# Expert copies with biases on GpSimd, packed output rows, wide-row zeroing and a reordered first layer

### What does this kernel compute?

```python
xn = layernorm(x)
expert, score = top_k(xn @ router + bias)
h = act(xn @ w1[expert] + b1[expert])      # 512, 2x512 gated, 2x256 gated
x = x + score * (h @ w2[expert] + b2[expert])
```

```python
D = exp(g_i - g_max_t); C = (q @ k.T) / sqrt(32) * D
out = (C @ v) / max(|C.sum()|, e); x = x + layernorm_per_head(out) * (1 + ln_weight)
```

### What does the change do?

Weights and biases of an expert lie in one row (`w1 | w2 | b1 | b2`, 1156, 1536 and 900 columns in `f0`, `f1`, `f3`), one GpSimd copy a tile moves it to a buffer of 8, and TensorE, ScalarE and VectorE read there. Outputs go to row `s * 128` of a short `slots_y`, which isn't zeroed; the routing computes a second list of slots for it. `slots_x` is zeroed from a tile of 2176 columns. In the mLSTM, VectorE computes the next arguments ahead of the output, and the last three steps of the output move to GpSimd.

```diff
-AHEAD = 4
+AHEAD = 8
...
-SLOTS = (E * NT + AHEAD * 2) * P
+SLOTS = (E * NT + E) * P
+MOST_TILES = MIX3.tiles
+ZERO_COLS = SLOTS // 8
...
                     weights.start_loads(engine)
-                    for slots in (slots_x, slots_y):
-                        engine.dma_start(slots.rearrange("(n p) d -> p n d", p=P),
-                                         zeros[:].unsqueeze(1).to_broadcast([P, SLOTS // P, D])).then_inc(Memory.zeroed, 16)
+                    engine.dma_start(slots_x.rearrange("(p n) d -> p (n d)", p=P).rearrange("p (r c) -> p r c", c=ZERO_COLS),
+                                     nil[:].unsqueeze(1).to_broadcast([P, SLOTS // ZERO_COLS, ZERO_COLS])).then_inc(Memory.zeroed, 16)
...
+            nc.gpsimd.memset(nil[:], 0.0).then_inc(nil_set, 1)
...
             def turn(b, j, now, before, ahead):
...
-                if now and not before:
+                if now and ahead:
                     arguments(b + 1, 1 - j)
                 if before:
-                    output(b - 1, lambda: arguments(b + 1, 1 - j) if ahead else None)
+                    output(b - 1)
...
+            def last_steps(b):
+                steps = Steps(pool, x_steps, b, 3)
+                steps.link(nc.gpsimd.tensor_tensor(h[:], h[:], rstd[:].unsqueeze(2).to_broadcast([P, TB * MH, MD]), ALU.mult))
+                flat = h[:].rearrange("p (t h) d -> p t (h d)", t=TB)
+                steps.link(nc.gpsimd.tensor_tensor(flat, flat, ln_scale[:].unsqueeze(1).to_broadcast([P, TB, D]), ALU.mult))
+                steps.link(nc.gpsimd.tensor_tensor(x[:, bass.ds(b * TB, TB), :], x[:, bass.ds(b * TB, TB), :], flat, ALU.add))
...
-                    first = sync.value_load(hold.start[0:1, bass.ds(s, 1)], min_val=0, max_val=SLOTS - P)
                     sync.wait_ge(y_ready, s + 1)
-                    sync.dma_start(slots_y[bass.ds(first, P), :], ys[:, r, :]).then_inc(row_out[r], 16)
+                    sync.dma_start(slots_y[bass.ds(s * P, P), :], ys[:, r, :]).then_inc(row_out[r], 16)
...
-                    need(pool, second_done, t - 1)
-                    nc.gpsimd.tensor_copy(w_now[:, b % 2, :], hold.w1[:, bass.ds(e * W, W)]).then_inc(w_ready, 1)
+                    need(pool, y_ready, t - AHEAD + 1)
+                    nc.gpsimd.tensor_copy(w_now[:, b, :], hold.w[:, bass.ds(e * mix.row, mix.row)]).then_inc(w_ready, 1)
...
-                    e = pe.value_load(hold.expert[0:1, bass.ds(t - 2, 1)], min_val=0, max_val=E - 1)
...
-                                                hold.w2[:, bass.ds(e * (HC * D) + c * D, D)],
+                                                w_now[:, (b - 2) % AHEAD, W + c * D:W + (c + 1) * D],
...
-            def keep_bias(s, b):
-                e = dve.value_load(hold.expert[0:1, bass.ds(s, 1)], min_val=0, max_val=E - 1)
-                need(dve, first_ready, s - 3)
-                nc.vector.tensor_copy(b_now[:, b, :], hold.b1[:, bass.ds(e * WC, WC)]).then_inc(b_ready, 1)
...
-                        e = dve.value_load(hold.expert[0:1, bass.ds(t - 3, 1)], min_val=0, max_val=E - 1)
```

More of the change, by code:

```diff
@@ L165, with mlstm_gates @@
 MSCALE = 1.0 / MD ** 0.5
-def mlstm_gates(nc, a, x, ident, xn_t, cols, later_loads):
+def mlstm_gates(nc, a, x, ident, xn_t, cols, nil, later_loads):
     g_col, e_col, neg_g_row = cols
@@ L214, in mlstm_gates @@
         row_out = mem.sem("row_out")
+        nil_set = mem.sem("nil_set")
         block = stack.enter_context(nc.Block())
@@ L310, in _ @@
             act.wait_ge(const_in, 48)
+            act.wait_ge(nil_set, 1)
             later_loads(act)
@@ L388, in mlstm_attention @@
         arg_steps = mem.sem("arg_steps")
+        x_steps = mem.sem("x_steps")
         block = stack.enter_context(nc.Block())
@@ L422, in _ @@
                     load(i * 2 + j, j)
+            sync.wait_ge(Memory.zeroed, 16)
         @block.gpsimd
@@ L426, in _ @@
             nc.gpsimd.memset(power[:], -0.5).then_inc(rstd_ready, 1)
+            pool.wait_ge(ones_set, 3)
             def queries(b, j):
@@ L432, in queries @@
                 nc.gpsimd.tensor_copy(q_t[:, j, :], xn_t[:, bass.ds(b * S, S)]).then_inc(q_ready, 1)
+            def last_steps(b):
[4 more added lines that the diff above has]
+                steps.link(nc.gpsimd.tensor_tensor(x[:, bass.ds(b * TB, TB), :], x[:, bass.ds(b * TB, TB), :], flat, ALU.add))
+                steps.close()
             def turn(b, j, now, before, ahead):
-                if ahead:
-                    queries(b + 1, 1 - j)
+                if now and (not isinstance(b, int) or b + 2 < B):
+                    queries(b + 2, j)
                 if before:
@@ L440, in turn @@
                     nc.gpsimd.tensor_tensor(rstd[:], var[:], power[:], ALU.pow).then_inc(rstd_ready, 1)
+                    pool.wait_ge(rstd_ready, b + 1)
+                    last_steps(b - 1)
             queries(0, 0)
+            queries(1, 1)
             turns(pool, turn)
@@ L472, in arguments, with output @@
                 steps.close()
-            def output(b, meanwhile):
-                steps = Steps(dve, steps_done, b, 13)
+            def output(b):
+                steps = Steps(dve, steps_done, b, 10)
                 steps.link(nc.vector.tensor_copy(e_now[:], e_col[:].rearrange("p t (h b) -> p t h b", b=B)[:, :, :, bass.ds(b, 1)]))
@@ L484, in output @@
                 steps.link(nc.vector.reciprocal(den[:], den[:]))
+                if not isinstance(b, int) or b > 0:
+                    dve.wait_ge(x_steps, b * 3)
                 nc.vector.tensor_tensor(h[:], o_ps[:, :, 0:MD], den[:].to_broadcast([P, TB * MH, MD]),
@@ L494, in output @@
                                         op0=ALU.mult, op1=ALU.add).then_inc(var_ready, 1)
[L495 to L500, removed]
                 steps.close()
@@ L587, in __init__ @@
         self.wide = 2 * h if gated else h
+        self.b1 = self.wide + h
+        self.b2 = self.b1 + self.wide // P
+        self.row = self.b2 + D if bias else self.b1
         tiles = k * NT + E - 1
@@ L626, in __init__ @@
         self.picked = mem.sbuf("route_picked", [P, K, TB, E])
-        self.slot = mem.sbuf("route_slot", [P, K, TB])
+        self.slot = mem.sbuf("route_slot", [P, K, NT])
+        self.slot_x = mem.sbuf("route_slot_x", [P, K, NT], U32)
+        self.skipped = mem.sbuf("route_skipped", [P, E])
+        self.skip = mem.sbuf("route_skip", [P, K, NT])
+        self.moved = mem.sbuf("route_moved", [P, K, NT, E])
         self.count = mem.sbuf("route_count", [P, E])
@@ L745, in choose @@
         for k in range(K):
-            r.step(nc.vector.tensor_tensor(self.chosen[:, now, k], self.columns(IOTA_E, E).unsqueeze(1).to_broadcast([P, TB, E]),
+            r.step(nc.vector.tensor_tensor(self.chosen[:, k, tiles, :], self.columns(IOTA_E, E).unsqueeze(1).to_broadcast([P, TB, E]),
                                            self.at[:, k, :].unsqueeze(2).to_broadcast([P, TB, E]), ALU.is_equal))
         r.settle()
-        both = self.chosen[:, now, 0]
+        both = self.chosen[:, 0, tiles, :]
         if K == 2:
             both = self.both[:, now]
-            r.link(nc.vector.tensor_tensor(both, self.chosen[:, now, 0], self.chosen[:, now, 1], ALU.add))
+            r.link(nc.vector.tensor_tensor(both, self.chosen[:, 0, tiles, :], self.chosen[:, 1, tiles, :], ALU.add))
         nc.vector.tensor_tensor(self.taken[:, now, 1, :], self.taken[:, now, 0, :], both[:, 0, :],
@@ L756, in seen @@
     def seen(self, c):
-        return self.both[:, c % 2] if self.mix.k == 2 else self.chosen[:, c % 2, 0]
+        return self.both[:, c % 2] if self.mix.k == 2 else self.chosen[:, 0, c * TB:(c + 1) * TB, :]
     def rank(self, pe, c):
@@ L769, in place @@
         nc, K, r = self.nc, self.mix.k, self.steps
+        tiles = slice(c * TB, (c + 1) * TB)
         dve.wait_ge(self.both_ready, c + 1)
@@ L784, in scatter @@
         if c == 0:
-            pool.wait_ge(Memory.zeroed, 32)
+            pool.wait_ge(Memory.zeroed, 16)
         for t in range(c * TB, (c + 1) * TB):
@@ L836, in tables @@
                                               in1=self.start[:], op0=ALU.mult, op1=ALU.add))
-        r.link(nc.vector.tensor_scalar(out=hold.start[:], in0=self.start[:], scalar1=0.0, scalar2=None, op0=ALU.max))
+        r.step(nc.vector.tensor_scalar(out=hold.start[:], in0=self.start[:], scalar1=0.0, scalar2=None, op0=ALU.max))
+        r.link(nc.vector.tensor_tensor(self.skipped[:], self.n_tiles[:], self.ends[:], ALU.subtract))
+        r.link(nc.vector.scalar_tensor_tensor(out=self.skipped[:], in0=self.skipped[:], scalar=float(P),
+                                              in1=self.columns(BASES, E), op0=ALU.mult, op1=ALU.add))
+        by_k = [P, self.mix.k * NT, E]
+        r.link(nc.vector.tensor_tensor(self.moved[:].rearrange("p k t e -> p (k t) e"),
+                                       self.chosen[:].rearrange("p k t e -> p (k t) e"),
```

(33 more changed lines are left out.)

46 lines of the change are left out of this document (16 added, 30 removed).

### What does the profiler show before the change?

One profiled execution on the slowest core, in us unless ns is written; L12 is line 12 of the kernel. 1 busy time (PEld: TensorE's weight loads), 2 busy tenths in 40 slices (PEclk: granted clock), 3 DMA queues, 4 the chain that ended last, 5 costly groups with the idle time before them and its releaser, 6 DMA issues. The chain is left out here.

```text
span 1501.0 us, 26509 instructions
## 1 busy us (share of the span) xinstructions
PE 1070.1 (71%) x7498; PEld 887.9 (59%) x7499; DVE 859.4 (57%) x3106; ACT 601.7 (40%) x1071; POOL 583.9 (39%) x751
## 2 busy tenths in 40 slices
PE   0416645947999966947999729999999877738740
PEld 0115634836788746936887407888877765526640
DVE  0236675437888553337998386777887215654432
ACT  0111101333666611233776436777777522213320
POOL 0101134224432034325442268677776501552226
PEclk9955555977999967977999969999999987768985
DMA  8940001151000001140000000000000003011112
GB/s 289 290 108 21 18 9 36 51 202 66 16 16 5 1 16 40 47 159 15 16 15 2 1 0 1 1 1 0 0 1 1 1 19 118 32 33 46 50 50 75
DMA packets 85561, 70.18 MB, mean 47 GB/s; under 512 B 16305, under 2 KB 81233, under 8 KB 83922
## 3 DMA queue, kind: packets, MB, share of 16 engines
q10 hardware_dynamic: 36880, 36.01, 7.3%
q1 hardware_dynamic: 44482, 24.52, 5.6%
q0 software_dynamic: 4096, 8.40, 1.9%
HBM read 39.95 MB, written 28.84 MB: 46 GB/s over the span
## 5 line engine op out<-in xcount | busy, mean ns | idle before, releaser
L1978 POOL TENSOR_SCALAR pk_ones_y<-pkw_iota,pk_y_t 128x128 f32<-128x128 f32 x256 | 228.7, 911 | 86.7 <-DVE pk_y_t L2147 73.0
L1670 ACT ACTIVATE h_p_t<-h_st_ps 128x512 f32<-128x512 f32 x256 | 148.3, 600 | 72.6 <-PE h_st_ps L1453 69.8
L1402 POOL CAST h_k_alone<-h_k_rows 32x512 fp32r<-32x512 f32 x128 | 78.3, 611 | 150.4 <-PE h_st_ps L1453 101.1
L1439 PE MATMUL h_sn_ps<-h_k_alone,h_q_rows 128*128 128x256 f32 x512 | 125.4, 331 | 9.2 <-DVE h_neg_max L1782 4.7
L1453 PE MATMUL h_st_ps<-h_q_less,h_k_alone 128*128 128x256 f32 x512 | 127.0, 332 | 2.0 <-ACT h_p_t L1670 1.9
L2018 PEld LDWEIGHTS pk_g_ps<-pk_by_token,pk_ones_y 128*128 128x128 f32 x1024 | 115.6, 192 | 0.4
L2018 PE MATMUL pk_g_ps<-pk_by_token,pk_ones_y 128*128 128x64 f32 x1024 | 115.2, 275 | 0.0
L1782 DVE CUSTOM_DVE_ANT_0 h_masked<-h_sn_ps,h_mask_q 128x256 f32<-128x256 f32 x256 | 96.1, 421 | 29.7 <-PE h_sn_ps L1439 24.9
L1439 PEld LDWEIGHTS h_sn_ps<-h_k_alone,h_q_rows 128*128 128x128 f32 x512 | 84.7, 203 | 31.0 <-DVE h_neg_max L1782 12.2
L2008 PE MATMUL pk_d_ps<-pk_xn_t,pkw_down 128*128 128x256 f32 x384 | 91.0, 394 | 14.2 <-ACT pk_acts L2046 14.2
L1453 PEld LDWEIGHTS h_st_ps<-h_q_less,h_k_alone 128*128 128x128 f32 x512 | 89.5, 193 | 8.2 <-ACT h_p_t L1670 3.7
(11 more groups left out here) (423 smaller groups left out, 2509.1 us busy)
## 6 DMA issues: line engine op xcount, KB each, us to landing
slots_x<-all_zeros ACTq DMA_DIRECT2D x1, 8704.0 KB, 41.6
slots_y<-all_zeros ACTq DMA_DIRECT2D x1, 8704.0 KB, 73.4
f_w<-in_f_w ACTq DMA_DIRECT2D x4, 2048.0 KB, 10.0
f_w<-in_f_w ACTq DMA_DIRECT2D x1, 4096.0 KB, 12.4
f3e_xs<-slots_x SPq DMA_DIRECT2D x40, 64.0 KB, 1.8
slots_y<-f3e_ys SPq DMA_DIRECT2D x40, 64.0 KB, 1.6
h_place<-in_heads_place SPq DMA_DIRECT2D x2, 1024.0 KB, 4.9
h_ctx_t<-in_ctx_t SPq DMA_DIRECT2D x16, 128.0 KB, 2.3
```

The source lines that it names most:

```text
L1402: last = nc.gpsimd.tensor_copy(k_alone[rows, c % 2, gp * 2:gp * 2 + 2, hh, :], k_rows[rows, gp * 2:gp * 2 + 2, :])
L1439: last = nc.tensor.matmul(sn_ps[n % 2][:, g, :], q_rows[:, c % 2, gp * 2 + g, qt * P:(qt + 1) * P], k_alone[:, c % 2, gp * 2 + g, hh, :], ...
L1670: nc.scalar.activation(p_t[:, n % 8], st_ps[n % 2][:], ACT.Exp, scale=hw.scale).then_inc(p_ready, 1)
L1978: last_one = nc.gpsimd.tensor_scalar(out=ones_y[:, j, 1, group, :], in0=iota[:], scalar1=y_t[:, 1, group:group + 1], scalar2=None, op0=ALU ...
```

### What were the times without the change?

| What | us |
|---|---|
| Median of 3 runs | 1503.3 (1500.77 to 1504.77) |
| The profiled execution's own time / its span | 1502.89 / 1501.0 |
| First transposition of the gates on TensorE starts | 53.13 |
| mLSTM attention, its first copy to the end of its last x update | 100.5 to 206.9 |
| `f0` weight copies, 24, first and last start, 613 ns each | 251.2, 305.1 |
| `f1` weight copies, 24, first and last start, 1040 ns each | 577.5, 642.5 |
| `f3` weight copies, 40, first and last start, 613 ns each | 1347.6, 1444.4 |
| `f1`, 577 to 653: TensorE busy of 76.0 | 70.0 |
| `f3`, 1347 to 1452: TensorE busy of 105.0 | 76.8 |

### What happened to the run time?

Change in run time: -6.2%.

The kernel after takes 1410.12 us, median of 4 runs (1409.35 to 1410.87), against 1504.03 (1500.77 to 1508.5, 4 runs): a ratio of 0.9381, 95% interval 0.9365 to 0.9397, or 93.9 us less. The profiled run of after took 1410.01 us, with a span of 1408.2.

What follows compares the result with a forecast made beforehand. ScalarE's hold at the start, the mLSTM's ring and SyncE's register reads in the experts were taken as the limits. Start -35, mLSTM -28, `f3` -26, `f0` -9 and routing +3 sum to -95: about 1408 us, range 1386 to 1430.

Steps and rivals of the forecast that it cites:

- Start, forecast -35: Kernel start: without the second zeroing the gates start near 16 us, not 53.1; 37 us off, less about 2.
- the zeroing itself ends later, behind them: Kernel start: the remaining zeroing ends after the gates; small transfers beside its long rows lose about 2 us.
- The rival, that long rows starve the small transfers: Start gains nothing, and GpSimd's copies over 3.5 us set every expert stage: about 1530 us; chance of slower 0.02.
- Its other half, GpSimd's copies of over 3.5 us: Expert stages: wider copies, register reads not overlapped and slowed by VectorE, exceed 3.5 us a tile and set every stage.
- mLSTM, forecast -28: mLSTM attention: turns fall from 12.8 to about 8.5 us; six full turns save 26 us, the tail about 2.
- the ring: mLSTM turn of 12.8 us: output 3.4, arguments 2.8, spread 1.0, output product 5.2; arguments ahead of output open it.
- the tail: End of the mLSTM: about 2 us saved; GpSimd takes the last steps in its idle time.
- `f3`, forecast -26: `f3` experts: without the store's register read on SyncE, a tile falls from 2.48 to 1.8 us; 26 us off.
- `f0`, forecast -9: `f0` experts: a tile falls from 2.34 us to TensorE's 1.95; 9 us off.
- `f1`, forecast 0: `f1` experts: bound by TensorE at 2.83 us a tile, which it keeps.
- The routing, forecast +3: Routing of the mixtures: six steps cost about 1 us a mixture, 3 us in all.

### Why was the prediction right or wrong?

The forecast went from 1503.3 us for the kernel before to 1408 us, range 1386 to 1430; 1410.1 was measured. The sum by the traces is -92.8 us against -95 forecast, but some of that closeness is luck: the gains of the start and of `f3` were 8.5 us larger than forecast, a cost of 3 us came to 1.3, and 13 us were lost where none or a gain was forecast.

The main cause of the measured outcome is that three limits went: ScalarE's hold behind a second zeroing (32.3 of the 39.0 us that the start gained; the other 6.8 came from the longer rows of the zeroing that is left), VectorE's wait for the output product in each turn of the mLSTM (22.8 us), and the pace of SyncE, which had two register reads to do for each tile of `f3` (`f3` gained 30.5 us, and 18.2 of them were lost again when the store's read alone was put back).

- **Start, forecast -35: right in its cause, measured -39.0.** ScalarE was held for 38.1 us while it issued the second of two zeroings; the gates' first product waited. With one zeroing the product moves from 53.13 to 15.35 us. With that one zeroing in the old short rows the product still came at 15.1, so it is the second zeroing that held the engine. The step that failed is "the zeroing itself ends later, behind them", with 2 us lost for small transfers. The trace shows the zeroing landing at 47.9 us, before the last of the gates' eight small moves was done (49.7). Long rows are written faster (8704 KB in 35.3 us, 44.5 in short rows), so the moves gained: all eight took 8.6 us from the first issue instead of 12.6, and 15.6 with short rows put back alone, when the attention began 6.8 us later and the kernel took 1418.7 us. Ahead of the moves 2.7 us were lost: from the first product to the first move it took 25.7 us instead of 23.0, as TensorE waited longer for VectorE's normalised rows (7.6 us instead of 5.0). The Trainium skill states (DMA: Bandwidth & Descriptors, Queues, rings and completion order) that a DMA engine takes the queues that have work in turn, a packet at a time. By that a small move should slow beside a long transfer, but not wait for its end. The traces agree: with both buffers zeroed in long rows, the moves' issues took up to 1.5 us, against 0.62 for the last four moves of after, and the moves were done at 61.1 us while the zeroing went on to 69.6.
- **The rival, that long rows starve the small transfers, fell for the same reason.** Its other half, GpSimd's copies of over 3.5 us, fell too: they took 0.94, 1.15 and 1.47 us, as scaled from 613 and 1040 ns for 512 and 1024 columns.
- **mLSTM, forecast -28, measured -22.8.** The turn was forecast to fall from 12.8 to about 8.5 us, and did: the seven intervals between the first and the last `c` (VectorE's product of the scores) went from 11.86 to 8.19 us each, -25.8 in all. With the arguments put back behind the output, and all else kept, the turn was 12.9 us, VectorE again waited 3.0 us for the output product, and the kernel took 1431.9 us. So the order alone opened the ring, and the three steps moved to GpSimd gave nothing by themselves (109.2 us of attention against 107.6 before). The step that failed is the tail, the time from the last `c` to the routing, with "about 2" us to be saved: it grew by 2.9 (16.5 to 19.4 us), 1.2 of them by GpSimd's steps alone (17.7 us with the old order). Turns that overlap more leave more to finish after the last: from the last `c` to the last output 10.4 us instead of 8.7, then GpSimd's steps (0.61, 0.72 and 0.72 us) where VectorE took 0.42 each, now in the open.
- **`f3`, forecast -26, measured -30.5.** SyncE's two register reads a tile were named as the limit. In the kernel before SyncE waited for others for only 3.9 of 80 us of the stage, and TensorE never waited there for GpSimd's copies. TensorE's weight loads stood idle for 3.9 us at the rows, and for 23.5 us, with no releaser shown, ahead of the second product, where its own read was. With the store's read put back alone, loads came 2.46 to 2.58 us apart in the steady state, TensorE waited for their rows, and the kernel took 1430.8 us. With the reads of TensorE and VectorE put back instead it took 1411.9 us. So SyncE's read is enough to bring the old pace back. What it alone would give, taken out of the kernel before with its four buffers and TensorE's read in place, was not tried. The term was somewhat small: a tile costs 2.51 us before by TensorE's first products, and 1.77 after, not 2.48 and 1.8, with TensorE busy for 67.7 of 68.9 us. Two details of the working were off. SyncE was to need about 1.65 us a tile without the read; it needs 1.84 in the loop, and only the rows loaded ahead hide that behind TensorE's 1.65. And what is left between two issues after the 0.35 us of the issue was taken for the register read. With the read put back that gap is 0.92 us, but the load itself lasts 0.26 to 0.28; the rest is register arithmetic, a bound check and short gaps, and without a read a gap of 0.19 us or more stays. The Trainium skill gives such a load a floor of about 600 ns (DMA: Bandwidth & Descriptors, Latency and other measured facts). The load instruction in these traces is shorter than that, and the measurement decides.
- **`f0`, forecast -9, measured -9.8: the limit was as forecast, what lifted it only in part shown.** It was put down to the same SyncE limit, and in the kernel before SyncE waited for only 4.0 of 57 us of the stage, with loads mostly 2.34 to 2.74 us apart. But with the store's read back `f0` kept its 47.4 us of first products, and with the reads of TensorE and VectorE back it took 47.2 (56.6 before). So no single read makes the gain. With eight buffers SyncE's turn was shorter even with the read, mostly 2.04 to 2.1 us, and loads may run further ahead; four buffers with the read gone were not tried. Some 2 us of the stage go with TensorE's granted clock: of the seven kernels with eight buffers it took 56.5 to 56.7 us in the three with 0.89 over the stage, the kernel after among them, and 54.1 to 54.7 in the four with 0.93 or 0.94.
- **`f1`, forecast 0, measured +1.0** in the stage; the spacing kept (2.90 and 2.88 us), TensorE-bound as forecast. The last store landed 3.2 us after its issue instead of 1.6, which is more than the loss.
- **The routing, forecast +3, measured +1.3** (0.2, 1.1 and 0): the added steps cost less than forecast; what hid the rest of them stays open.
- **The 16-head layers, not in the sum, measured +7.1.** They were passed over: the diff moves VectorE's constants ahead of its wait for the first gathered rows, and VectorE then waits 5.87 us for the masks with those rows already there. With only that undone the kernel took 1403.1 us (1400.6 to 1410.5) against 1410.1; in the layers themselves 2.0 us came back in the first and 1.9 in the second, and the second's stretch differs by up to 5 us between kernels that all keep the move. Of the rest, a second gather that lands late in the first layer has no cause shown by a run. Argued only: the next expert weights now load as one transfer of 6144 KB (17.6 us) where two of 4096 and 2048 KB went before, at the time of that gather. In the second layer, with no such load beside it, undoing the move left the first product of the heads only 0.5 us late, in the first layer 3.5.

### What carries over to other kernels?

When an issue of a DMA lasts tens of microseconds in a profile, the engine is held there, and work behind it on that engine pays; drop the transfer or give it to an engine with nothing to do, and shape what is left so that it is over before small transfers need the queues. In a ring of engines, first ask for the order that lets the next batch's head start ahead of this batch's end; count the tail separately, since more overlap leaves more to drain. Where an engine hardly waits and is still late, count its own instructions, those around the expensive-looking one too. And price every moved line of a diff, even one that only changes places ahead of a wait: a wait inside it moves too.

### What did the runs show of the hardware?

- How long an engine is held by a second zeroing of 8704 KB depends on its form: 38.1 us behind a first in rows of 512 bytes, 8.3 us in rows of 8704 bytes. A single one took 0.45 and 0.69 us to issue in the two forms.
- Zeroing, measured from its issue, ran at about 196 KB a microsecond in short rows and 247 in long ones (8704 KB in 44.5 and 35.3 us), with 4624 KB of expert weights loading beside it in both.
- A register load on SyncE lasts 0.26 to 0.28 us, but with the register arithmetic and the bound check around it the gap between a load's and a store's issue in the loop of `f3` was 0.82 to 0.97 us, against 0.19 to 0.28 without a read. With two such reads a tile took SyncE 2.5 us there, and mostly 2.04 to 2.1 in `f0`, where fewer register instructions stood around them.
- A lead of loads can hide a slower queue for part of a stage: with SyncE's second read put back, TensorE mostly kept 1.65 us a tile until the 23rd of the 40 tiles of `f3`, and 14 us were lost behind it.
- Stages whose code an edit leaves alone differed by 2 us between these kernels. In `f0` (54.1 to 56.7 us) the granted clock went with it: 0.93 to 0.94 in the short stages and 0.89 in the long ones, with TensorE at 0.50 at the start of the stage in all of them. In `f1` the last store landed after 3.2 us in after (77.6 us) and after 1.5 with the constants put back (75.7). From the second 16-head layer to `f3` the kernels differed by 7 us (693.1 to 700.0), for which no cause was found.
